# Delta-rule attention with a mixture of experts: mix weights moved ahead of the down projection, experts packed in 14 tiles and summed in one PSUM bank, one order per engine

### What is the reference?

```python
# x: (16, 512, 128); E = 8 experts, I = 176 inner values each, SI = 352 shared ones
x = x + attn(layernorm(x))
xf = layernorm(x).reshape(-1, 128)
scores = softmax(xf @ gate_w.T)
w = scores * in_top2(scores)                               # (n, 8)
g, u = split(einsum('nh,eih->nei', xf, experts_gate_up))
h = silu(g) * u                                            # (n, 8, 176)
expert_out = einsum('nei,ehi->neh', h, experts_down)
out = einsum('neh,ne->nh', expert_out, w)
shared = silu(xf @ shared_gate_w.T) * (xf @ shared_up_w.T) @ shared_down_w.T
x = x + out + sigmoid(xf @ shared_expert_gate_w.T) * shared
```

### What was edited?

- The mix weights are transposed (`mixT`) and applied to `hid`, the inner values, ahead of the down product. They have to be there on all partitions: for the first three quarters SyncE writes the transposed weights to DRAM and reads them back repeated over the partitions (`mixb`), and GpSimd multiplies (`scale`); in the last quarter TensorE repeats them with a selection matrix (`cast`, weights split in high and low) and VectorE multiplies from PSUM.
- The 48 values left over of the eight experts are packed in 3 full tiles in place of 4 half-used ones: 14 tiles in place of 15, and the down product has 14 matmuls for each block of 128 tokens in place of 19.
- All of these accumulate in one bank; one VectorE addition per quarter adds the residual. `wsum`, its scaled evictions and `combine` are gone.
- The networks of the four quarters are one sequence `SEQ` over the banks: the down product of quarter 0 stands inside the network of quarter 1, that of quarter 1 inside that of quarter 2.
- Each engine has its own order. `K`, `Q`, `X` and `KTb` have one buffer for each quarter in place of two, `hid` has two slots; the raw weights share the memory of `hid`. Several waits move within their function.

```diff
+RT = E * IR // P
+ST_ = (SI + P - 1) // P
+FT = E + RT + ST_
+CUT = IR // RT
-FFN = [("x2T", 0, "dve"), ("logitsT", 0, "act"), ("logits", 0, "dve")]
-for _k in range(FB):
-    FFN += [("gate", _k, "act"), ("up", _k, "dve")]
-for _t in range(NJ):
-    FFN += [("down", 3 * _t + _q, "act") for _q in range(3)]
+MIX_AT, DOWN_AT = 9, 6
+SCALED = ((0, 1), (2, 3), (4, 5), (6, 7), tuple(range(E, E + RT)), tuple(range(E + RT, FT)))
+CASTS = 5
+def ffn_list(c):
+    down = lambda of: [("down", (of, g), "dve" if g == len(SCALED) - 1 else None) for g in range(len(SCALED))]
+    items = [("x2T", c, "dve"), ("logitsT", c, "act"), ("logits", c, "dve")]
+    for k in range(FT):
+        items += [("gate", (c, k), "act"), ("up", (c, k), "dve")]
+        if k == MIX_AT:
+            items.append(("mixT", c, "act"))
+        if k == DOWN_AT and 0 < c < STEPS - 1:
+            items += down(c - 1)
+    if c == STEPS - 1:
+        items += [("cast", g, "dve") for g in range(CASTS)]
+    return items + (down(c) if c >= STEPS - 2 else [])
...
-ORDER = order()
-def steps(body):
-    for c, item in ORDER:
+ORDERS = {who: order(who) for who in PLACES}
+def steps(body, who):
+    for c, item in ORDERS[who]:
         body(Step(0, c), c, item)
...
-        def combine(eng, chain, at, u, j, n=None):
-            n = at if n is None else n
-            eng.wait_ge(ffn_act, done(n.at(per(FFN, "act"), 1 + FB + 3 * j + 2)))
-            w = wsum[:, j % 2]
-            chain.start(at, 4 * j)
-            chain.link(eng.tensor_tensor(w[:, 0:4, :], w[:, 0:4, :], w[:, 4:8, :], ALU.add))
...
-            eng.tensor_tensor(x1[:, u, j, :], w[:, 0, :], w[:, E, :], ALU.add).then_inc(y_ready if n is at else y_last, 1)
...
+            def spread_mix(n):
+                sp.wait_ge(ffn_act, eviction("mixT", n.c))
+                plain(sp)
+                sp.dma_start(m_rows[n.c % 2], mixT(n.c)[0:E + 1, :]).then_inc(mix_out, 16)
+                sp.wait_ge(hid_scaled, done(n.at(len(SCALED), -1)))
+                plain(sp)
+                sp.wait_ge(mix_out, n.at(16, 16))
+                plain(sp)
+                sp.dma_start(mixb[:, 0:E + 1], over(m_rows[n.c % 2], 0, P)).then_inc(mix_in, 16)
+                sp.dma_start(mixb[:, E + 1], over(m_rows[n.c % 2, 0:E], 1, P // E)).then_inc(mix_in, 16)
...
+                elif name == "cast":
...
+                    for half in range(2):
+                        for z in range(2):
+                            mm = pe.matmul(bank[:, half * FREE:(half + 1) * FREE], sel[0:E + 1, 2 * k + half, :], mixT_s[1 - z][0:E + 1, :],
+                                           start=z == 0, stop=z == 1)
                 else:
-                    j, part = k // 3, k % 3
...
-                    if part < 2:
-                        for e in range(PAIRS):
-                            pe.matmul(bank[:, e * D:(e + 1) * D], hid[:, PAIRS * part + e, cols], wdown[:, PAIRS * part + e, :],
-                                      start=e == 0, stop=False, skip_group_check=True)
-                        r = slice(REST[part], REST[part] + 64)
-                        for e in range(PAIRS):
-                            mm = pe.matmul(bank[:, e * D:(e + 1) * D], hid[r, E + e, cols], wdown[r, E + PAIRS * part + e, :],
-                                           start=False, stop=e == PAIRS - 1, skip_group_check=True)
-                    else:
-                        for s in range(3):
-                            mm = pe.matmul(bank[:, 0:D], hid[:, FB - 3 + s, cols], wdown[:, 2 * E + s, :], start=s == 0, stop=s == 2)
+                    of, g = k
+                    if k == (0, 0):
+                        pe.wait_ge(down_in, 16 * (2 + E))
+                    if of < STEPS - 1:
+                        pe.wait_ge(hid_scaled, done(len(SCALED) * of + g))
+                    else:
+                        pe.wait_ge(ffn_dve, eviction("cast", min(g, CASTS - 1)))
+                    for j in range(NJ):
+                        for e in SCALED[g]:
+                            mm = pe.matmul(bank[:, j * P:(j + 1) * P], hid[:, of % 2, e, j * P:(j + 1) * P], wdown[:, e, :],
+                                           start=j == 0 and e == 0, stop=e == FT - 1, skip_group_check=True)
...
-                    for e in range(4 * part, min(4 * part + 4, E + 1)):
-                        ins = act.activation(wsum[:, j % 2, e, :], bank[:, (e % 4) * D:(e % 4 + 1) * D], ACT.Copy,
-                                             scale=mixw[:, j, e:e + 1])
...
+                elif name == "cast":
+                    if k < CASTS - 1:
+                        h = hid[:, n.c % 2, 2 * k:2 * k + 2, :]
+                        dve.tensor_tensor(h, h, bank[:, :].rearrange("p (e t) -> p e t", e=2), ALU.mult).then_inc(ffn_dve, 1)
...
+                else:
+                    x = x1[:, k[0]]
+                    dve.tensor_tensor(x, bank[:, 0:FREE].rearrange("p (j d) -> p j d", j=NJ), x, ALU.add).then_inc(ffn_dve, 1)
...
+            def scale(n, g):
+                a, b = SCALED[g][0], SCALED[g][-1] + 1
+                pool.wait_ge(mix_in, n.at(32, 32))
+                pool.wait_ge(ffn_dve, eviction("up", (n.c, b - 1)))
+                weight = mixb[:, a:b] if g < len(SCALED) - 2 else over(mixb[:, E + (g < len(SCALED) - 1)], 1, b - a)
+                h = hid[:, n.c % 2, a:b, :]
+                pool.tensor_tensor(h, h, weight, ALU.mult).then_inc(hid_scaled, 1)
```

More of the change, by code:

```diff
@@ L43 @@
 NG = OFF[SRC] // GCOLS
[L46 to L48 removed]
+BLOCKS_AT = (0, 3, 6, E, E + RT, FT)
 def part_of(k):
@@ new lines, with place, banks @@
+FFNS = [ffn_list(c) for c in range(STEPS)]
+SEQ = [item for items in FFNS for item in items]
+WHERE = {item[:2]: i for i, item in enumerate(SEQ)}
+def place(n, q):
+    return sum(len(items) for items in FFNS[:n.c]) + q
+def banks():
+    bank, earlier, latest = [], [], {}
+    ring, s = list(range(FFN_BANKS)), 0
+    for i, (name, key, _) in enumerate(SEQ):
+        if name == "x2T" and key == STEPS - 1:
+            ring, s = [(s + b) % FFN_BANKS for b in range(FFN_BANKS)] + list(range(FFN_BANKS, FFN_BANKS + 4)), 0
+        if name == "down" and key[1]:
+            bank.append(bank[-1])
+            earlier.append(None)
+        else:
+            bank.append(ring[s % len(ring)])
+            earlier.append(latest.get(bank[-1]))
+            s += 1
+        latest[bank[-1]] = i
+    return bank, earlier
@@ L143, with product, eviction @@
+BANK, EARLIER = banks()
+def product(name, key):
+    return done(WHERE[name, key])
+def eviction(name, key):
+    i = WHERE[name, key]
+    return done(sum(x[-1] == SEQ[i][-1] for x in SEQ[:i]))
 PREP = [("xT", "dve"), ("k", "act"), ("q", "act"), ("v", "act"), ("beta", "act"), ("norms", "act"), ("kscale", "dve"),
@@ L172 @@
[L172 to L179, removed]
@@ new lines @@
+    act=dict(
+        ln1=(0, 10, 15, 16),
+        split=(1, 5, 24, 48, 49, 64),
+        prep=(2, 3, 4, 6, 9, 11, 12, 13, 18, 19, 20, 21, 22, 23, 25, 26, 28, 30, 31, 32, 33, 39, 40, 42, 43, 45,
+        46, 50, 52, 53, 59, 60, 61, 62, 75, 78, 88, 94, 99, 104, 110, 114, 115, 122, 127, 128, 129, 143, 164, 174,
+        181, 193),
+        conv=(7, 8, 27, 29, 54, 58, 123, 124),
+        inverse=(14, 34, 66, 132),
+        silu=(17, 37, 85, 148),
+        blocks=(35, 56, 65, 73, 126, 147, 158, 232),
+        u=(36, 38, 41, 44, 47, 51, 55, 63, 67, 71, 74, 79, 87, 93, 103, 105, 131, 133, 137, 141, 146, 153, 162,
+        173, 194, 199, 203, 230, 231, 233, 234, 240),
+        O=(57, 68, 102, 118, 161, 185, 235, 251),
+        osquare=(69, 121, 186, 252),
+        osum=(70, 125, 191, 253),
+        oT=(72, 130, 192, 254),
+        ln2=(76, 134, 195, 255),
+        ffn=(77, 80, 86, 81, 82, 83, 84, 89, 90, 91, 92, 95, 96, 97, 98, 100, 101, 106, 107, 108, 109, 111, 112,
[7 rows of a table added]
+    ),
@@ new lines @@
+    pool=dict(
+        split=(0, 1, 47, 48, 64, 72),
+        bias=(2, 3, 4, 5),
+        mix=(6, 24, 49, 78),
+        cross=(7, 8, 9, 10, 11, 12, 13, 14, 15, 17, 18, 19, 20, 21, 22, 25, 26, 27, 28, 29, 30, 31, 32, 33, 34, 35,
+        37, 38, 39, 40, 50, 51, 52, 53, 54, 55, 56, 59, 62, 63, 65, 66, 68, 69, 70, 79, 80, 81, 82, 83, 85, 86, 87,
+        88, 89, 95, 96, 98, 99, 100),
+        values=(16, 36, 67, 94),
+        blocks=(23, 43, 58, 61, 74, 77, 111, 113),
+        stage=(41, 45, 46, 57, 71, 97, 103, 105),
+        usum=(42, 44, 60, 73, 84, 101, 112, 114),
+        scale=(75, 76, 90, 91, 92, 93, 102, 106, 107, 108, 109, 110, 115, 116, 117, 118, 119, 120),
+        sel=(104,),
+    ),
@@ L219 @@
+    sp=dict(
+        rep=(0, 1, 4, 6, 9, 11, 12, 13),
+        spread=(2, 3, 5, 7, 10, 14, 15, 16),
+        mixout=(8, 18, 20),
+        store=(17, 19, 21, 22),
+    ),
 )
@@ L226 @@
     solve=[(r,) for r in range(2 * SRC)],
-    ffn=[(q,) for q in range(len(FFN))],
+    scale=[(g,) for g in range(len(SCALED))],
     u=[(j, i) for j in range(NJ) for i in range(LINKS)],
@@ L291, in delta_rule_moe_block @@
```

(93 more changed lines are left out.)

366 lines of the change are left out of this document (198 added, 168 removed), and 38 rows, old and new, of tables (ffn, solve).

### Where does the old version spend its time?

One profiled execution on the slowest core, in us unless ns is written; L12 is line 12 of the kernel. 1 busy time (PEld: TensorE's weight loads), 2 busy tenths in 40 slices (PEclk: granted clock), 3 DMA queues, 4 the chain that ended last, 5 costly groups with the idle time before them and its releaser, 6 DMA issues.

```text
span 244.7 us, 6605 instructions; the slowest of 8 cores (241.8 to 244.7 us)
## 1 busy us (share of the span) xinstructions
PE 206.2 (84%) x2468; PEld 162.0 (66%) x2468; DVE 165.6 (68%) x461; ACT 141.2 (58%) x362; POOL 89.6 (37%) x150
## 2 busy tenths in 40 slices
PE   0298766798778896999999998999899999979891
PEld 0266524575345552788987686789678899859891
DVE  4346749897699967698998677899546471316533
ACT  2277244565456855985696573558676437375342
POOL 5133690008600397771000899610039401450000
PEclk9999998899999999999999999999999999999997
DMA  5994000000000000110200011020000000000000
GB/s 102 294 321 192 0 3 0 0 0 4 0 4 0 3 3 0 25 36 3 54 3 0 3 36 25 27 51 0 3 4 3 25 0 4 0 24 0 1 3 21
DMA packets 6720, 7.81 MB, mean 32 GB/s; under 512 B 2592, under 2 KB 5792, under 8 KB 6432
## 3 DMA queue, kind: packets, MB, share of 16 engines
q1 hardware_dynamic: 6688, 7.38, 11.0%
HBM read 6.07 MB, written 1.31 MB: 30 GB/s over the span
## 4 chain that ended last, share of the span: by engine, by line
PE 52%; DVE 18%; ACT 10%; issue 8%; DMA 5%; POOL 5%; SPq 2%; ACTq 0%; DVEq 0%; POOLq 0%
PE ps_f L554 6%; DVE tmp L1145 5%; PE ps_f L768 4%; DVE X L1147 4%; PE ps_f L555 4%; PE ps_f L556 4%; PE ps_f L758 4%; PE ps_f L754 3%; POOL G L1368 3%; PE ps_prep L597 3%; PE ps_a L627 3%; DMA c_all<-in_consts 3%; PE ps_b L610 2%; DVE cv L1094 2%; PE ps_w L636 2%
## 5 line engine op out<-in xcount | busy, mean ns | idle before, releaser
L554 PE MATMUL ps_f<-x2T_high,w_low 128*128 128x256 f32 (+1 forms) x106 | 34.8, 328 | 1.4 <-issue 1.4
L1145 DVE TENSOR_TENSOR tmp<-G,X 128x480 f32<-128x480 f32 (+14 forms) x60 | 29.4, 490 | 5.9 <-POOL G L1368 3.8
L555 PE MATMUL ps_f<-x2T_low,w_high 128*128 128x256 f32 (+1 forms) x106 | 29.8, 281 | 0.0
L556 PE MATMUL ps_f<-x2T_high,w_high 128*128 128x256 f32 (+1 forms) x106 | 29.7, 280 | 0.0
L1268 DVE TENSOR_TENSOR hid<-silu,ps_f 128x256 f32<-128x256 f32 x51 | 21.1, 418 | 11.5 <-ACT silu L966 8.9
L966 ACT ACTIVATE silu<-ps_f 128x256 f32<-128x256 f32 x51 | 19.4, 383 | 16.4 <-PE ps_f L556 15.6
L768 PE MATMUL ps_f<-c_all 128*128 128x256 f32 x104 | 28.5, 413 | 0.0
L1147 DVE TENSOR_TENSOR X<-X,tmp 128x480 f32<-128x480 f32 (+14 forms) x60 | 26.0, 433 | 1.4
L1368 POOL TENSOR_TENSOR G<-X,K 128x240 f32<-128x240 f32 (+14 forms) x60 | 24.8, 449 | 0.6
L1403 POOL TENSOR_TENSOR UF<-Uh 128x128 f32<-128x128 f32 x8 | 4.5, 561 | 52.3 <-ACT Uh L910 52.3
L554 PEld LDWEIGHTS ps_f<-x2T_high,w_low 128*128 128x128 f32 (+1 forms) x106 | 19.5, 184 | 5.7 <-issue 4.0
(11 more groups left out here) (194 smaller groups left out, 472.7 us busy)
## 6 DMA issues: line engine op xcount, KB each, us to landing
whole<-in_split SPq DMA_DIRECT2D x1, 1925.0 KB, 12.6
w_all<-in_weights SPq DMA_DIRECT2D x1, 1216.0 KB, 16.2
UX<-u_rows SPq DMA_DIRECT2D x16, 64.0 KB, 2.3
c_all<-in_consts SPq DMA_DIRECT2D x1, 516.0 KB, 13.6
u_rows<-KTb SPq DMA_DIRECT2D x2, 256.0 KB, 15.5
out_y<-x SPq DMA_DIRECT2D x4, 128.0 KB, 1.9
xin<-in_x SPq DMA_DIRECT2D x1, 384.0 KB, 14.5
c_all<-in_consts SPq DMA_DIRECT2D x1, 339.0 KB, 6.9
```

The source lines that it names most:

```text
L554: pe.matmul(o, lhs[1], rhs[0], start=True, stop=False)
L555: pe.matmul(o, lhs[0], rhs[1], start=False, stop=False)
L556: return pe.matmul(o, lhs[0], rhs[0], start=False, stop=True)
L1145: solve_chain.step(dve.tensor_tensor(tmp[:, :, :, 0:m], over(Ts, 1, 2), over(Xu[:, :, :, s], 3, m), ALU.mult))
```

### What were the times without the change?

| what | value |
| --- | --- |
| device time, median of 3 runs | 247.22 us (246.34 to 247.36) |
| span of the profiled execution, slowest core (core 2) | 244.7 us (cores: 241.8 to 244.7) |
| PE busy | 206.2 us (84%) |
| DVE busy | 165.6 us (68%) |
| ACT busy | 141.2 us (58%) |
| POOL busy | 89.6 us (37%) |
| DMA | 7.81 MB, mean 32 GB/s |
| chain that ended last | PE 52%, DVE 18%, ACT 10%, issue 8%, DMA 5%, POOL 5% |

### Faster or slower?

Change in run time: +6.0%.

The changed kernel is slower: 263.02 us as the median of 4 runs (261.1 to 265.95) against 246.94 us for the kernel before, a ratio of 1.0595 (95% interval 1.0516 to 1.0673). The ratio takes fast runs alone, and two of the four runs of the changed kernel (263.74 and 265.95 us) were slow ones. The prediction was 236.5 us with a chance of 0.88 for faster, so it missed on size and on side.

A forecast was written before the change was run, and what follows sets the result against it. The prediction took TensorE to bound the kernel from about 100 us to the last network's start; 5 us, about 3.2 us and 2 to 3 us made about 11 of 247.2 us, so 236.5 us, between 230 and 243.5.

The forecast's parts named there:

- From about 100 us TensorE bounds the kernel, so that matmuls taken away there shorten the program.: From about 100 us to the last network's start: TensorE bounds, so removed matmuls shorten the program, though not in full.
- Half of 10.4 us of removed matmuls reaches the end.: First three quarters: 10.4 us of matmuls removed, less some 0.7 for transposed mix weights; about half, 5 us, reaches the end.
- The last quarter saves 3.2 us.: Last quarter: 3.5 us of matmuls and 2.8 of tail saved, 2.4 for casting and about 0.7 waiting paid; about 3.2 together.
- ScalarE freed and own orders: 2 to 3 us.: Scaled evictions gone free ScalarE for the recurrence, own orders remove waits behind the common list: 2 to 3 us, least certain.
- The rival, GpSimd's scaling after a trip through DRAM, 250 us.: Quarter 2's down product waits for scaling (some 9 us per quarter), VectorE's solves hold the rest: about 250 us; slower 0.08.
- the removed work: Per quarter: one gate and up tile (0.72 us) and 10 of 38 down matmuls (2.75 us), 3.5 us together.

### Why was the prediction wrong?

The main cause of the slowdown from 246.9 to 263.0 us is that the down products of quarters 0 and 1 stand in the network of the next quarter, where the change put them because the weighted inner values come late. In a kernel with the 14 tiles, the single bank and the one common order of the kernel before, but without any scaling in the first three quarters, leaving these two down products in their own quarter gave 244.38 us (0.9927 of the time before, 0.9908 to 0.9946), and moving only them gave 259.92 us (1.0566, 1.0538 to 1.0594): 15.5 us for a move that adds no instruction. The second cause is the way of the weights through DRAM and GpSimd: the changed kernel without it took 255.29 us (1.0322, 1.0269 to 1.0375), so it costs 2.6%, some 6.7 us. The rest, from 0.9927 to 1.0322, is the deferral together with what the engines' own orders do themselves, which no run takes apart.

- **From about 100 us TensorE bounds the kernel, so that matmuls taken away there shorten the program.** This step failed. From 120 to 140 us TensorE was busy for 19.39 of 20 us, but the down product of quarter 0, which stood there in pieces between 122 and 136 us, held hardly anyone up: from 120.9 to 130.9 us the chain that ended last went through VectorE, and only 2.2 us of down matmuls, from 131.6 us on, stand on it. The prediction had a VectorE busy for 18.12 of 20 us in its own row for 100 to 120 us. With 5.6 us of down matmuls in that stage or none, the stage took 40.5 and 40.6 us.
- **The move itself.** The diff's list showed the down products inside the next network, and the prediction counted what was removed, with no term for what was moved. That is the missing term, and the largest. In the two later stages the kernel with the moved products was 6.8 and 8.0 us longer (42.3 to 49.1, 34.0 to 42.0 us). The last of them has more work. The one before has not, 507 matmul records against 508, but its 28 down matmuls stand in one block at 153 us, during which VectorE was busy for 1.78 of 8 us, against 6.20 with the products in their own quarter. In the profile of the changed kernel such a block of 6.32 us stands on the chain at 192 us.
- **The clock.** No term either. The emptied stretch from 120 to 140 us had 16.15 us of PE in place of 19.39, and the mean granted clock fell from 1.00 to 0.75, half of the stretch at 1.2 GHz: TensorE was busy for 2.04 us of the four from 128 to 132 us, and had 0.50 from 132 to 140. The Trainium skill, page "TensorE: Matmul & The Clock Gate", section "HAM oscillation — how this bites in real kernels", describes such a loss: TensorE waits between two bursts of matmuls and starts the next at half clock. The trace agrees (0.75). It is the smaller part: with 28 useless matmuls in each of the two emptied places the ratio fell from 1.0566 to 1.0428 and the time from 259.92 to 258.23 us, so some 2 to 3 us.
- **Half of 10.4 us of removed matmuls reaches the end.** Measured with the down products in place, the whole kernel gained only 1.9 us (246.27 to 244.38), where this half and the last quarter were to give 8.2, although the stage to `x1` of the last quarter, where TensorE does bound, fell from 39.1 to 34.0 us. The stage before it grew from 39.9 to 42.3 us; on the slowest core of each TensorE was idle for 5.4 us of it in place of 1.6, and its granted clock was 0.92 in place of 1.00. So part of the gain was given back there.
- **The last quarter saves 3.2 us.** The mechanism was right: the 20 casting matmuls took 2.58 us, with no wait behind them, where 2.4 plus 0.7 was estimated, the addition 0.42 us as estimated. On the core whose clock stayed full in the tail (core 6) the last quarter took 29.9 us against 32.9 before, 3.0 saved; the median over the cores is 1.5 us (32.8 to 31.3). The term was too large because of the clock: on the slowest core the last down product took 8.09 us at a mean clock of 0.79, on core 6 6.46 us for the same 56 records.
- **ScalarE freed and own orders: 2 to 3 us.** In the first stage the own orders lost: `x1` of quarter 0 came after 93.7 us against 90.5, and after 91.0 and 91.2 us in the unscaled kernels with the common order. As a whole they helped. Between the two kernels with deferred down products and no scaling they are 2.3% better (1.0322 against 1.0566), and with the weights' detour in place the common order took 278.44 us against 263.02.
- **The rival, GpSimd's scaling after a trip through DRAM, 250 us.** The side was right and the detour does cost, 2.6%. The way was another. The down product of quarter 2 did not wait for the scaling in the changed kernel (it did for 4.5 us when all engines walked the common order, and there the detour cost 6.8%, 1.0566 to 1.1287). In the changed kernel there was a pause of 3.4 to 5.9 us of TensorE during the broadcast of 1280 KB on seven of eight cores, with half clock behind it. The pause was gone on all eight when 80 KB were moved. That brought no clear gain (1.0521 against 1.0595, with intervals that overlap): the scaling then started earlier, and VectorE's products beside it took 1.30 us in place of 0.28. The Trainium skill, page "SBUF — State Buffer", section "Who interferes with whom", says that a VectorE instruction with two inputs in SBUF contends with a GpSimd instruction that reads SBUF, and the trace agrees: both products read two SBUF tiles.

What stays open: under the own orders the deferral was not tried apart from the orders (no run had the own orders with the down products in their own quarter), so 15.5 us holds for the common order, and the share of the deferral in the changed kernel is read from its chain and stages. The deferred products were not tried in pieces, as they had stood in their own quarter, so that how much of the cost is the block and how much the place is not known. What the pause is stays open too. "issue" as its releaser and a transfer of instructions in the same stretch suggest that TensorE waits for its own instructions, but no run shows it; and the other two broadcasts of the changed kernel, and those under the common order, had no such pause.

### What carries over to other kernels?

A full TensorE row does not say that TensorE bounds: ask of each block of matmuls who waits for it, and whether removing it would leave idle time or move the next event. In this kernel 5.6 us of matmuls beside VectorE's chain cost nothing, and the same work in the next full stretch, in one block, held up the other engines for about its whole length, with a slower clock behind the stretch that it left. So count what a diff moves as well as what it removes, and when weights have to be spread over partitions, price the broadcast and the engine that multiplies where they fall in time.

### What did the runs show of the hardware?

- A broadcast of 1280 KB with the DMA engines at 0.92 went together with a standstill of TensorE of 3.4 to 5.9 us that no semaphore explains, on seven of eight cores. It was absent with 80 KB and without a broadcast, but also in the first two broadcasts of the same kernel and in a kernel that made the same broadcasts under the common order, so the broadcast alone does not make it.
- A GpSimd product of 512 columns beside VectorE's 128x128 products made these 1.30 and 1.25 us long in place of 0.28 and 0.29, while GpSimd's own took no longer (2.55 us for two, against 1.28 us each for such a product in the kernel before).
- Useless matmuls in two emptied places went with a ratio of 1.0428 in place of 1.0566; 46 others, spread over the changed kernel, slowed it by 3.9% (ratio 1.1010 against 1.0595).
- A down matmul of 128 columns with 128x128 weights leaves two records and took 0.226 us back to back at full clock (6.32 us for 28); in the kernel before, one took 0.27 us, with 128 rows and with 64 (1.09 us for four of either). Why was not tried; it makes the removed work larger than estimated, not smaller.
